# Side rows copied to their places in 16-row pieces, constants built in place, two weighings and the order of TensorE moved

### Which function is being tuned?

```python
x = x + attn(layernorm(x), w_qkvb, w_o, ln_g, ln_b)      # delta-rule memory over 16 heads of 64, then w_o, layer norm
x = x + xattn(layernorm(x), ctx_1024, mask, fside, ...)   # per head of 8:
#   T = Q K^T / sqrt(8) + fside;  T = where(mask_i * mask_j == 0, -1e9, T);  out = softmax(T) V;  out WO^T + WO_b
x = x + ffn(layernorm(x), w_gate, w_up, w_down)           # h = silu(gate) * up on int8-quantised rows, ternary weights
```

### What was edited?

The scratch of 17 rows goes. Each of the eight places in `Kx` gets its 16 side rows straight from the input, and its penalty row by a copy of its own from a scratch of one row; each half of the positions has its own semaphore, and units 0 to 3 wait for the first half alone.
`tri_s` is written by 31 GpSimd memsets, the three rows come by DMAs that read one row for 128 partitions, and `mq` is still a product with ones, but late, and ScalarE copies it.
`weigh(1)` directly follows `weigh(0)`, with the last context keys and values behind it; values, their projections and the first context blocks are interleaved, over other banks; ScalarE's copies follow the new order.
`mean_weights` on VectorE moves behind the layer norms of the second stage.
The products of ones become 3 single ones between the Gram matrices, 4 instead of 6 ahead of the scores, 10 instead of 4 ahead of `turn_rows(1)`, and 6 new ones ahead of `turn_hidden(1)`.

```diff
--- before.py
+++ after.py
@@ -62,11 +62,10 @@
 def bank_uses():
 
     uses = [(("xT", 0), 6), (("xT", 1), 7), (("beta",), 6)]
-    uses += [(("tri",), 2), (("rows",), 3), (("mq",), 5)]
-    uses += [(("v", k), 7 - k % 2) for k in range(PAIRS // 2)]
-    uses += [(("vo", k, e), (0, 6)[k % 2] + e) for k in range(PAIRS // 2) for e in range(2)]
-    uses += [(("xk", 0), 0), (("xv", 0), 1), (("xk", 1), 5), (("xv", 1), 1), (("xk", 2), 0),
-             (("xv", 2), 1), (("xv", 3), 5), (("xk", 3), 2), (("wmean",), 1)]
+    uses += [(("v", 0), 7), (("v", 1), 6), (("vo", 0, 0), 0), (("vo", 0, 1), 1), (("v", 2), 7),
+             (("vo", 1, 0), 2), (("vo", 1, 1), 3), (("v", 3), 6), (("xk", 0), 5), (("vo", 2, 0), 0), (("vo", 2, 1), 1),
+             (("xv", 0), 4), (("vo", 3, 0), 2), (("vo", 3, 1), 3), (("xk", 1), 5), (("xv", 1), 0), (("xk", 2), 1),
+             (("xv", 2), 4), (("xk", 3), 5), (("xv", 3), 0), (("wmean",), 1), (("mq",), 1)]
     number, table = {}, {}
     for use, bank in uses:
         number[bank] = number.get(bank, 0) + 1
...
@@ -296,9 +295,6 @@
             sp.dma_start(wqk_s[:, 2:4], wqk[:, 2:4]).then_inc(wqk_in[1], 16)
             sp.dma_start(wqk_s[:, 4:8], wqk[:, 4:8]).then_inc(wqk_in[2], 16)
             sp.dma_start(lay_s[:, :], lay).then_inc(lay_in, 16)
-            sp.dma_start(side_dram[0:B], fside.rearrange("b t k -> b (t k)")).then_inc(side_sent, 16)
-            sp.wait_ge(pen_ready, 1)
-            sp.dma_start(bass.AP(tensor=side_dram.tensor, offset=B * T * NB, ap=[[NB, T], [1, NB]]), pen[:, :]).then_inc(side_sent, 16)
             sp.dma_start(wv_s[:, :], wv).then_inc(wv_in, 16)
 
             filled(sp, ("beta",))
@@ -313,19 +309,22 @@
             sp.dma_start(xc_s[:, :], xcols).then_inc(rows_in, 16)
             for k, q in enumerate(GROUP):
                 sp.dma_start(xc_g[32 * k:32 * k + 32, :], xcols[32 * q:32 * q + 32, :]).then_inc(rows_in, 16)
+            for n, r in enumerate((ln_g, ln_b, xbo)):
+                sp.dma_start(rows[:, n, :], r.partition_broadcast(P)).then_inc(lines_in, 16)
             sp.dma_start(fw_f[:, :, :], fw).then_inc(fw_in, 16)
             sp.dma_start(perm[:, :, :].rearrange("p j m -> p (j m)"), order).then_inc(perm_in, 16)
 
-            sp.wait_ge(side_sent, 32)
+            sp.wait_ge(pen_ready, 1)
+            sp.dma_start(pen_dram[0], pen[:, :]).then_inc(pen_sent, 16)
+            sp.wait_ge(pen_sent, 16)
             for n in range(2):
                 for k in (2 * n, 2 * n + 1):
                     drained(sp, ("xk", k))
                 for a in range(2):
                     for k in range(2):
-                        lo = 64 * k + 32 * (1 - a)
-                        sp.dma_start(Kx[a][lo:lo + SIDE, 8 * n:8 * n + 8, :].rearrange("b t k -> b (t k)"),
-                                     bass.AP(tensor=side_dram.tensor, offset=8 * n * NB,
-                                             ap=[[T * NB, SIDE], [1, 8 * NB]])).then_inc(side_in, 16)
+                        lo, half_t = 64 * k + 32 * (1 - a), slice(8 * n, 8 * n + 8)
+                        sp.dma_start(Kx[a][lo:lo + B, half_t, :], fside[:, half_t, :]).then_inc(side_in[n], 16)
+                        sp.dma_start(Kx[a][lo + B:lo + B + 1, half_t, :], pen_dram[:, half_t, :]).then_inc(side_in[n], 16)
             for j in range(TILES):
                 sp.wait_ge(dn_added, j + 1)
                 sp.dma_start(out[j], x2[:, j, :]).then_inc(out_sent, 16)
@@ -352,10 +351,10 @@
                                           start=True, stop=True)
                 mm.then_inc(qk_full, 1)
 
-            def keep_warm(n, k=0):
+            def keep_warm(n, k=4):
 
                 for _ in range(n):
-                    nc.tensor.matmul(p_s[0][:, k, 0:P], ones[:, :], ones[:, :], start=True, stop=True)
+                    nc.tensor.matmul(ps[:, k, 0:P], ones[:, :], ones[:, :], start=True, stop=True)
 
             def grams(n):
 
@@ -386,22 +385,17 @@
             pe.wait_ge(wb_in, 16)
             produced(nc.tensor.matmul(take(("beta",))[0:H, 0:TOK], wb_s[:, :], xT[:, :], start=True, stop=True), ("beta",))
             project_qk(2)
-            pe.wait_ge(c_in, 16)
-            produced(nc.tensor.matmul(take(("tri",)), ones[0:1, :], consts[:, :], start=True, stop=True), ("tri",))
             project_qk(3)
-            pe.wait_ge(lines_in, 48)
-            produced(nc.tensor.matmul(take(("rows",))[:, 0:3 * D], ones[0:1, :], lines[:, :], start=True, stop=True), ("rows",))
             project_qk(4)
-            pe.wait_ge(mqf_ready, 1)
-            produced(nc.tensor.matmul(take(("mq",))[:, 0:TOK], ones[0:1, :], mq_f[:, :], start=True, stop=True), ("mq",))
             project_qk(5)
-            for use in (("tri",), ("rows",), ("mq",)):
-                drained(pe, use)
             pe.wait_ge(kq_ones, 1)
+            keep_warm(1, 7)
             grams(0)
             project_qk(6)
+            keep_warm(1, 7)
             grams(1)
             project_qk(7)
+            keep_warm(1, 7)
             grams(2)
             grams(3)
             def values(k):
@@ -416,6 +410,7 @@
 
 
                 c, lo = k // 2, 4 * (k % 2)
+                drained(pe, ("v", 2 * c))
                 drained(pe, ("v", 2 * c + 1))
                 o = [take(("vo", k, e)) for e in range(2)]
                 for b in range(4):
@@ -450,20 +445,22 @@
             for n in range(NQ, 2 * NQ):
                 grams(n)
             values(1)
-            values(2)
-            values(3)
             pe.wait_ge(wo_in, 16)
 
             pe.wait_ge(relu_done, PAIRS)
             pe.wait_ge(exp_done, PAIRS)
-            for k in range(PAIRS // 2):
-                project_values(k)
+            project_values(0)
+            values(2)
             pe.wait_ge(gram_act, 2 * NQ)
             pe.wait_ge(gram_dve, 2 * NQ)
+            project_values(1)
+            values(3)
             pe.wait_ge(ctx_in, 16)
             pe.wait_ge(xw_in, 16)
             context_keys(0)
+            project_values(2)
             context_values(0)
+            project_values(3)
             context_keys(1)
             context_values(1)
             context_keys(2)
@@ -486,13 +483,16 @@
                         mm.then_inc(att_full, 1)
 
             weigh(0)
+            weigh(1)
+            context_keys(3)
             context_values(3)
-            context_keys(3)
             pe.wait_ge(wsum_ready, 3)
             produced(nc.tensor.matmul(take(("wmean",))[:, 0:3], ones[:, :], wsum[:, :], start=True, stop=True), ("wmean",))
-            keep_warm(2 * WARM)
-            weigh(1)
-
+            keep_warm(2 * WARM, 2)
+            pe.wait_ge(mqf_ready, 1)
+            produced(nc.tensor.matmul(take(("mq",))[:, 0:TOK], ones[0:1, :], mq_f[:, :], start=True, stop=True), ("mq",))
+            keep_warm(2, 2)
+            drained(pe, ("xv", 2))
 
             for j in range(TILES):
                 pe.wait_ge(x1n_ready, j + 1)
@@ -505,8 +505,8 @@
                 for a in range(2):
                     mm = nc.tensor.matmul(p_xq[:, a], wq_g[:, a, :], x1T[:, P * j:P * j + P], start=True, stop=True)
                 mm.then_inc(xq_full, 1)
-            pe.wait_ge(side_in, 16 * 8)
-            keep_warm(3 * WARM)
+            pe.wait_ge(side_in[0], 16 * 8)
+            keep_warm(2 * WARM)
 
             def scores(u):
 
@@ -517,6 +517,8 @@
                     pe.wait_ge(qx_pool, 2)
                 if u % 2 == 0:
                     drained(pe, ("xk", u // 2))
+                if u == UNITS // 2:
+                    pe.wait_ge(side_in[1], 16 * 8)
                 if u == 0:
 
                     drained(pe, ("xv", 3))
@@ -622,11 +624,12 @@
             turn_rows(0)
             gate_up(0)
             project_cross(1)
-            keep_warm(2 * WARM)
+            keep_warm(5 * WARM)
             turn_rows(1)
             gate_up(1)
             turn_hidden(0)
             project_down(0)
+            keep_warm(3 * WARM, 5)
             turn_hidden(1)
             project_down(1)
 
@@ -636,9 +639,6 @@
             act.dma_start(id_s[:, :], ident).then_inc(id_in, 16)
             act.dma_start(mask_i[:, :], mask).then_inc(mask_in, 16)
             act.dma_start(mq_i[:, :], mask_q).then_inc(mq_in, 16)
-            act.dma_start(consts[:, :], tri).then_inc(c_in, 16)
-            for n, r in enumerate((ln_g, ln_b, xbo)):
-                act.dma_start(lines[:, D * n:D * n + D], r).then_inc(lines_in, 16)
             for j in range(TILES):
                 filled(act, ("xT", j))
                 freed(nc.scalar.activation(xT[:, P * j:P * j + P], bank(("xT", j))[:, 0:P], ACT.Copy), ("xT", j))
@@ -693,28 +693,35 @@
 
             for n in range(NQ, 2 * NQ):
                 copy_grams(n)
-            copy_values(1)
-            copy_values(2)
-            copy_values(3)
-            for k in range(PAIRS // 2):
+            def copy_projected(k):
                 for e in range(2):
                     filled(act, ("vo", k, e))
```

(51 more changed lines are left out.)

### Where does the old version spend its time?

One profiled execution on the slowest core, in us unless ns is written; L12 is line 12 of the kernel. 1 busy time (PEld: TensorE's weight loads), 2 busy tenths in 40 slices (PEclk: granted clock), 3 DMA queues, 4 the chain that ended last, 5 costly groups with the idle time before them and its releaser, 6 DMA issues.

```text
span 107.5 us, 2662 instructions; the slowest of 8 cores (104.7 to 107.5 us)
## 1 busy us (share of the span) xinstructions
PE 80.0 (74%) x979; PEld 58.4 (54%) x980; DVE 66.3 (62%) x253; ACT 57.1 (53%) x172; POOL 32.1 (30%) x83
## 2 busy tenths in 40 slices
PE   6999997999799967939940940196597897784851
PEld 6986544788687743508630930195465663271430
DVE  0420674469999999994168647002658779557861
ACT  0424856685654675895690232003999996511610
POOL 2510080065000000000037102800766858428210
PEclk9999999999966999999997555555999999678555
DMA  2898599950000000000000000000000000000000
GB/s 57 187 179 168 171 242 259 275 211 6 3 0 6 0 6 6 0 8 26 32 27 26 29 26 26 20 0 0 0 6 0 0 6 3 0 0 6 0 24 24
DMA packets 3207, 5.56 MB, mean 52 GB/s; under 512 B 1197, under 2 KB 2017, under 8 KB 3050
## 3 DMA queue, kind: packets, MB, share of 16 engines
q1 hardware_dynamic: 2864, 5.24, 18.8%
q10 hardware_dynamic: 330, 0.14, 0.5%
HBM read 5.23 MB, written 0.29 MB: 51 GB/s over the span
## 4 chain that ended last, share of the span: by engine, by line
PE 51%; ACT 14%; DMA 14%; DVE 11%; issue 7%; POOL 1%; SPq 1%; ACTq 0%; DVEq 0%
DMA Kx<-side_scratch 14%; PE ps L358 9%; PE ps L371 8%; ACT pb L739 7%; PE ps L351 7%; PE ps L412 5%; PE ps L425 4%; PE ps L443 3%; PE ps L435 3%; PE ps L590 2%; ACT Kx L683 2%; ACT fw_b L710 2%; PE ps L530 2%; DVE mx L1220 1%; PE ps L574 1%
## 5 line engine op out<-in xcount | busy, mean ns | idle before, releaser
L358 PE MATMUL ps<-ones 128*128 128x128 f32 x70 | 14.3, 379 | 7.5 <-DMA Kx<-side_scratch 6.4
L358 PEld LDWEIGHTS ps<-ones 128*128 128x128 f32 x70 | 13.5, 290 | 7.8 <-DMA Kx<-side_scratch 6.7
L739 ACT ACTIVATE pb<-ps,mx 128x128 f32<-128x128 f32 x32 | 11.3, 377 | 9.0 <-DVE mx L1220 8.9
L858 POOL TENSOR_TENSOR pb<-pb,rden 128x256 f32<-128x256 f32 x14 | 8.6, 613 | 8.9 <-DVE rden L1227 8.3
L954 DVE SCALAR_TENSOR_TENSOR KQ<-feat 128x512 f32<-128x512 f32 x8 | 5.6, 695 | 9.1 <-ACT feat L653 9.1
L809 POOL TENSOR_SCALAR rstd<-mv 128x1 f32<-128x1 f32 x6 | 1.4, 229 | 32.3 <-DVE mv L932 32.2
L653 ACT ACTIVATE feat<-ps 128x512 f32<-128x512 f32 x16 | 8.5, 588 | 4.5 <-PE ps L351 4.5
L1220 DVE TENSOR_REDUCE mx<-ps 128x4 f32<-128x512 f32 x8 | 5.5, 686 | 7.2 <-PE ps L530 7.2
L371 PE MATMUL ps<-KQ 64*128 64x80 f32 x128 | 8.5, 277 | 1.5 <-DVE KQ L954 0.8
L371 PEld LDWEIGHTS ps<-KQ 64*128 64x128 f32 x128 | 7.7, 188 | 3.1 <-issue 2.8
L351 PE MATMUL ps<-xT,wqk_s 128*128 128x256 f32 x32 | 8.8, 401 | 0.2 <-issue 0.2
(11 more groups left out here) (159 smaller groups left out, 171.0 us busy)
## 6 DMA issues: line engine op xcount, KB each, us to landing
ctx_s<-in_ctxT SPq DMA_DIRECT2D x1, 1024.0 KB, 8.6
fw_f<-in_fw SPq DMA_DIRECT2D x1, 768.0 KB, 7.9
Kx<-side_scratch SPq DMA_DIRECT2D x8, 68.0 KB
wqk_s<-in_wqk SPq DMA_DIRECT2D x2, 256.0 KB, 4.6
wqk_s<-in_wqk SPq DMA_DIRECT2D x1, 512.0 KB, 8.5
wv_s<-in_wv SPq DMA_DIRECT2D x1, 512.0 KB, 6.1
wo_s<-in_wo SPq DMA_DIRECT2D x1, 512.0 KB, 5.3
xw_s<-in_xw SPq DMA_DIRECT2D x1, 256.0 KB, 8.8
```

What stands on the lines that cost most here:

```text
L358: nc.tensor.matmul(p_s[0][:, k, 0:P], ones[:, :], ones[:, :], start=True, stop=True)
L739: last = nc.scalar.activation(pb[:, u % 2, i, :], p_s[u % 2][:, i // 2, P * (i % 2):P * (i % 2) + P], ACT.Exp, bias=mx[:, u % 2, i:i + 1], ...
L858: nc.gpsimd.tensor_tensor(pb[:, u % 2, i], pb[:, u % 2, i], rden[:, u % 2, i].unsqueeze(2).broadcast_to([P, 2, NB]), ALU.mult).then_inc(pn ...
```

### How long did it take before?

| what | value |
|---|---|
| time, median of 3 (lowest to highest) | 109.26 us (109.15 to 113.76) |
| the profiled execution's own time | 109.24 us |
| its span, slowest of 8 cores (range) | 107.5 us (104.7 to 107.5) |
| busy: PE, DVE, ACT, POOL | 74%, 62%, 53%, 30% |
| chain of waits by engine | PE 51%, ACT 14%, DMA 14%, DVE 11%, issue 7% |
| busiest single entry of the chain | DMA Kx<-side_scratch, 13.6% |
| stretch 55 to 69.5 us: PE busy, granted clock | 4.21 of 14.5 us, 0.60 |
| stretch 55 to 69.5 us: DMA share of 16 engines, rate | 0.07, 26 GB/s |
| stretch 75 to 88 us: ACT busy | 12.88 of 13 us |

### Did it help?

Change in run time: -7.7%.

The kernel after takes 100.97 us (median of 4 runs; 100.71 to 102.95), the one before 109.21 us in the same comparison: a ratio of 0.9235, with a 95% interval of 0.9212 to 0.9259, so 8.2 us less. The forecast was 99.4 us, between 96.8 and 102.4.

The account below looks back on a forecast made before the run. Bound by one transfer, the side rows into Kx; then by the row of layer norms and queries. First maximum at 62.9 instead of 73.56 gives 10.7 us, less 1.2, plus 0.3: 9.8, so 109.26 becomes 99.4 us (96.8 to 102.4).

Parts of the forecast that it names:

- The step on the DMA engines: Side rows into Kx: at 26 GB/s, about one of 16 engines; 16-row pieces spread and land a few us after keys.
- its second leg: Side rows into Kx: even at the old rate the first half is there by about 57 us, ahead of its use.
- The recurrence: Spreads of 1.05 and 0.84 us taken out of the projections, so the recurrence ends about 2 us earlier.
- weigh(1): Between the recurrence's last transpose (49.48) and xa (54.45): weighing directly behind leaves about 0.6 us of matmul, gaining 4.4 us.
- mean_weights behind the norms: From xa to last Qx: it and ScalarE's 2.21 us of rounding come ahead of x1T's copies, about 2.6 us more.
- The units: First divisions after the first maximum: GpSimd's share of Qx, no longer hidden under the DMA wait, delays them; 1.2 us lost.
- The end: Longer products of ones at the end shorten some matmuls and delay others: 0.3 us gained.

### Why was the prediction right, and where its terms were off?

**The main cause of the gain is that the first scores no longer wait for all the side rows.** In the kernel before, eight pieces of 17 rows came in one behind another at 25 to 27 GB/s and a DMA share of 0.06 to 0.07, about one of 16 engines; they took some 23 us from the time the first half of the keys was written, and the last landed 3 us after the queries were complete on the slowest core (69.46 against 66.37 us), with 2.93 us of idle matmuls and a unit of scores behind it. Taking just this away gives most of the 8.2 us, in any of three ways: pieces of 16 rows straight from the input 102.48 us, the same pieces cut into 16 and 1 rows 102.21 us (a single run), or the old pieces with the first units waiting for their half alone 102.24 us, against 109.46 us for the kernel before beside them. The change does two of the three; in the kernel before, one was enough. By the medians of the eight cores the first of the three kernels takes its first maximum 7.6 us sooner after the start of the norms, and its eight units then take 1.6 us longer.

**The step on the DMA engines was right, and so was its second leg.** The prediction took the rate for one engine's and expected 16 rows to spread. With 16 rows and 1 row from the same scratch everything had landed before 60 us instead of near 68. The Trainium skill, page "DMA: Bandwidth & Descriptors", section "Why a DMA increments its semaphore by 16 and not by 1", says that a copy uses the largest number of engines up to 16 that divides its slowest dimension on both sides, which gives 1 for 17 rows and 16 for 16; the trace agrees for 17 rows, with a share of 0.06 to 0.07. With the same pieces cut into 16 and 1 the share was 0.26 and the rate 70 GB/s from 44 to 48 us; how many engines a piece of 16 rows used isn't shown. The prediction also said that the first half would arrive in time even at the old rate; the kernel with two semaphores and the old pieces showed it, its first maximum at 64.63 us while 27 GB/s went on to 68 us.

**The rest of the change and the side part overlap.** With all of the change but its side part the kernel took 105.19 us, 3.9% off. That is about 4.3 us. Most of it is seen on core 1: the last piece landed 2.6 us earlier, as the keys were written earlier, and four idle products fewer behind it saved 0.85 us. The side part alone brings about 7 us; together they bring 8.2 and not 11, because until the first scores the side rows and the queries run side by side and the later of the two ends the stretch. The prediction worked this out as one path and so did not count it twice.

**The recurrence: right.** Without the spreads of the triangle, the three rows and mq between the projections, it ends 2.1 us earlier after VectorE's first write of keys and queries (KQ; 39.0 to 36.9 us); 2 us were expected from 1.05 and 0.84 us of removed matmuls. All of it lies where they stood: the eighth KQ starts 11.0 us after the first instead of 13.2, on every core. No run took the spreads out alone. The triangle written by GpSimd memsets stood in nobody's way: on core 1 its first user starts in the chain at 25.38 us, where the operation before it ends (25.12 us, 0.25 us long).

**weigh(1): right in kind, too large.** 4.4 us were expected from weighing directly behind the recurrence, measured were 2.8 (3.6 to 0.8 us from the recurrence's last transpose to xa, the addition that begins the norms). The number was read from the slowest core, where the gap was 4.97 us; five of the eight had 3.6 us or less.

**mean_weights behind the norms: the term was mis-sized, 2.6 us expected, 4.3 measured.** From the end of x1n, the normalised rows, to the first Qx, the first queries set in place, it was 3.4 to 3.9 us and is now 7.9 to 8.4 (medians 3.6 and 7.9). Before, on core 0 (start us, us, engine, line):

```profile
59.51 0.35 DVE L939 TENSOR_SCALAR x1n<-xs,mv,rstd 128x128 f32<-128x128 f32 x1 [0.71 <-POOL rstd L810]
63.74 0.64 DVE L1212 TENSOR_TENSOR Qx<-qraw,q_sel 128x128 f32<-128x128 f32 x2
```

After, on core 1, x1n ends at 53.05 us and the first Qx starts at 61.47. The prediction counted VectorE's small operations and ScalarE's 2.21 us of rounding, and missed the spread of mq: in the new table it shares bank 1 with `wmean`, so its product waits for `mean_weights` to empty the bank (53.64 us, 1.20 us long), and ScalarE copies mq ahead of the roundings. That puts 1.8 us on core 1 between the end of the scales that the roundings need (wsc, 53.34 us) and the first rounding (55.14). With `mean_weights` moved ahead of the norm that follows `weigh(1)` the stretch took 3.4 us and the time fell to 98.44 us, 0.9019 of the kernel before where the change stands at 0.9235: this placement costs it about 2.4 us.

**The units: right in size partly by luck, the cause only half borne out.** 1.2 us were expected to be lost in the first divisions to GpSimd, whose 2.99 us of placings (its share of Qx) are no longer hidden; the stretch of eight units grew by 1.5 us. The delay is there: GpSimd's first division starts 3.17 us after the first maximum instead of 1.81, on every core. Core 0 before, with its first maximum at 73.56 us, and core 1 after, with 64.03:

```profile
75.37 1.31 POOL L858 TENSOR_TENSOR pb<-pb,rden 128x256 f32<-128x256 f32 x2 [5.87 <-DVE rden L1227]
```

```profile
64.25 2.99 POOL L881 TENSOR_TENSOR Qx<-qraw,q_sel 128x512 f32<-128x512 f32 x2 [11.58 <-DVE Qx L1205]
67.20 2.33 POOL L871 TENSOR_TENSOR pb<-pb,rden 128x256 f32<-128x256 f32 x4
```

But with the placings given to VectorE, and the first division at 1.87 us, the units still took 16.8 us, against 17.1, and the time was not measurably less. What goes with the length is the granted clock of the early units. The two windows below are the second 4 us of the stretch on cores 0 and 3 of the kernel before, in one and the same execution (length, busy us of PE, PEld, DVE, ACT, POOL, granted clock, DMA share, GB/s):

```profile
77.50:81.50 4.00, 3.39 (x77) 2.48 (x81) 2.50 (x11) 4.00 (x19) 2.58 (x6) 1.00 0.02 4
```

```profile
75.00:79.00 4.00, 4.00 (x55) 2.83 (x54) 1.84 (x7) 2.63 (x11) 1.98 (x4) 0.50 0.01 4
```

At the full clock ScalarE sets the pace (4.00 of 4 us busy), and the eight units of core 0 take 14.5 us. At half TensorE does; core 3 stays there for the first 8 us, and its units take 16.3. After the change core 1 reads:

```profile
64.03:68.00 3.97, 0.93 (x17) 0.59 (x18) 2.33 (x8) 3.01 (x16) 3.75 (x4) 0.85 0.00 0
68.00:72.00 4.00, 4.00 (x44) 2.56 (x48) 1.50 (x6) 2.14 (x10) 2.71 (x5) 0.50 0.01 4
72.00:81.18 9.18, 8.10 (x154) 5.77 (x151) 5.70 (x20) 8.85 (x42) 5.78 (x11) 0.91 0.01 2
```

TensorE is idle for three of the first 4 us and then works at half clock. All eight cores do so after the change, at 0.50 from 4 to 8 us behind the first maximum, and none takes less than 17.05 us. With the placings on VectorE the two cores whose clock was at 1.00 from 6 and 8 us on took 15.5 and 15.9 us, the other six, where it came about 10 us behind or later, 16.8 to 16.9. The lengthening came with the end of the wait: with the side rows straight from the input and nothing else changed the units took 17.2 us, with all of the change but its side part 15.7. No run changed the clock alone, so that it is the cause is read from cores that differ in it, not shown by an experiment.

**The end: about right.** 0.3 us were expected from the longer products of ones; the last stretch is 0.5 us shorter. No run changed those products alone, so the cause stays open.

**The sum.** The prediction added stages of one core, the slowest of the profile before. Its weigh(1) term was 1.6 us too large and its mean_weights term 1.7 us too small, both in favour of the change; the other terms came out 0.6 us better together, so the medians of the stages fall by 7.1 us and not by 9.8. The time fell by 8.2 us all the same, since it goes by the slowest core: in the profile before its span was 2.3 us over the median of the eight (107.5 against 105.2), in the runs after, but for the profiled one, 0.5 to 1.1 us. That core lost 1.4 us to six of the others in the feed-forward; from 91.59 to 95.24 us its granted clock was 0.55, and in the same stretch it was 0.53 on core 7, which lost as much, and 1.00 on cores 1 and 3, which didn't. That the forecast lay only 1.6 us below the measured time owes something to this, and the forecast had not reckoned with it.

### What carries over to other kernels?

A wait for several transfers ends with the last of them: before making the transfers faster, see whether the first user needs all of them, for a second semaphore bought the same 7 us here, in the kernel before, as spreading the pieces. Where a DMA stretch shows a share of 1/16, look at the row count of the pieces. An operation moved off one path should be followed through everything that waits for it, the bank it empties among them: the small `mean_weights` held up a product, a copy and three roundings.

### What was not expected of the hardware?

Cores of one execution of the same program go through the same units at different granted clocks: in the kernel before 1.00 (2.4 GHz) on one and 0.50 (1.2 GHz) on another in the second 4 us behind the first maximum, with 14.5 and 16.3 us for the eight units. A stretch of one core, above all the slowest, is thus no measure of a term; the eight cores are.
